# Down-projection units laid in pairs, the first four multiplied as two pairs of 256 columns

**Profiler page.** The page is one execution under the profiler, slowest core; times in us unless marked ns, Lnnn a source line. Parts: engine busy times, 40 slices in busy tenths (PEclk is TensorE's granted clock), DMA queues, the critical chain, the costliest instruction groups (busy, mean ns, idle before and its releaser), DMA issues.

```text
span 200.2 us, 2899 instructions; the slowest of 8 cores (197.0 to 200.2 us)
## 1 busy us (share of the span) xinstructions
PE 153.2 (77%) x1040; PEld 108.1 (54%) x1040; DVE 164.1 (82%) x264; ACT 110.3 (55%) x142; POOL 114.5 (57%) x105
## 2 busy tenths in 40 slices
PE   0369698459759599993039996979998945999994
PEld 0123483245724344442026984859977824889993
DVE  0466869999999995999899989497998889989353
ACT  2025054675406585009472999876385798707760
POOL 0010994009979079993528979698857903258800
PEclk9999889957979999999556997999999985699999
DMA  5899699593950499069805999985999751001032
GB/s 92 252 297 301 225 330 278 140 386 92 265 177 0 92 267 352 25 193 316 327 7 164 311 280 322 354 290 166 299 293 359 298 202 79 3 0 29 28 92 68
DMA packets 9469, 40.29 MB, mean 201 GB/s; under 512 B 1394, under 2 KB 3826, under 8 KB 5744
## 3 DMA queue, kind: packets, MB, share of 16 engines
q1 hardware_dynamic: 9456, 40.11, 63.3%
HBM read 37.49 MB, written 1.05 MB: 192 GB/s over the span
## 4 chain that ended last, share of the span: by engine, by line
DVE 40%; PE 28%; DMA 9%; ACT 7%; issue 6%; POOL 5%; SPq 5%; DVEq 0%; POOLq 0%; ACTq 0%
DVE am L785 14%; PE work L1301 12%; DMA raw<-in_wgu 9%; PE work L1270 7%; POOL stage L529 3%; DVE ws L802 3%; ACT wT L612 2%; PE work L1198 2%; PE work L1214 2%; DVE region L1026 2%; DVE region L999 2%; DVE region L868 2%; DVE M L863 1%; DVE region L883 1%; DVE M L871 1%
## 5 line engine op out<-in xcount | busy, mean ns | idle before, releaser
L785 DVE TENSOR_REDUCE am<-raw 128x2 f32<-128x2048 f32 (+2 forms) x28 | 67.0, 2394 | 4.4 <-DMA raw<-in_wgu 3.5
L529 POOL TENSOR_SCALAR stage<-raw,rw 128x1024 int8<-128x1024 f32 x43 | 47.5, 1120 | 33.8 <-DVE rw L808 29.4
L612 ACT ACTIVATE wT<-slots 128x2048 bf16<-128x2048 int8 (+1 forms) x22 | 39.6, 1835 | 15.9 <-PE slots L1139 12.0
L1270 PE MATMUL work<-region,wT 128*128 128x256 bf16 (+1 forms) x352 | 43.4, 283 | 1.0 <-ACT region L746 1.0
L1270 PEld LDWEIGHTS work<-region,wT 128*128 128x128 bf16 (+1 forms) x352 | 35.7, 102 | 6.9 <-ACT region L746 1.8
L1301 PE MATMUL work<-region 128*128 128x128 bf16 x352 | 26.0, 233 | 1.7 <-ACT region L759 1.7
L1157 PE MATMUL work<-region,const 128*128 128x512 f32 x28 | 17.9, 789 | 10.9 <-DVE region L825 8.3
L1301 PEld LDWEIGHTS work<-region 128*128 128x128 bf16 x352 | 22.9, 105 | 4.9 <-ACT region L759 2.4
L655 ACT ACTIVATE region<-work 128x512 f32<-128x512 f32 x18 | 10.5, 595 | 21.5 <-PE work L1157 17.9
L533 POOL TENSOR_SCALAR stage<-raw,rw 128x2560 int8<-128x2560 f32 x6 | 14.4, 2397 | 9.5 <-DVE rw L808 8.7
L1139 PE MATMUL slots<-ident,stage 128*128 128x128 f32 x86 | 14.5, 289 | 7.0 <-POOL stage L529 7.0
(11 more groups left out here) (112 smaller groups left out, 235.8 us busy)
## 6 DMA issues: line engine op xcount, KB each, us to landing
raw<-in_wgu SPq DMA_DIRECT2D x21, 1024.0 KB, 8.7
raw<-in_wd SPq DMA_DIRECT2D x6, 1376.0 KB, 8.2
region<-in_wd SPq DMA_DIRECT2D x2, 1376.0 KB, 10.4
region<-in_ctx SPq DMA_DIRECT2D x2, 512.0 KB, 9.9
xl<-in_x SPq DMA_DIRECT2D x4, 256.0 KB, 7.7
region<-region SPq DMA_DIRECT2D x4, 256.0 KB, 5.4
out<-xl SPq DMA_DIRECT2D x7, 128.0 KB, 1.8
region<-in_w_rms SPq DMA_DIRECT2D x1, 512.0 KB, 7.3
```

The costliest lines, as they stand in the source:

```text
L529: pool.tensor_scalar(to[:, g * D:(g + 1) * D], raw_gu(u)[:, g, :], rw[:, u, g:g + 1], 1.0, ALU.mult, ALU.mult).then_inc(rounded_by_pool, 1)
L612: act.activation(wT[:, u % WT_SLOTS].rearrange("p g (b e) n -> p (g b) e n", e=QUAD)[:, 0:blocks], slot_bytes(at, 0, blocks), ACT.Copy).th ...
L785: dve.tensor_reduce(am[:, u, 0:n], src, AX_X, ALU.max, apply_absolute_value=True).then_inc(row_max_done, 1)
L1270: mm = pe.matmul(bank[0:n, g * L:(g + 1) * L], w, qT[:, k, :], start=(k == 0), stop=(k == NK - 1))
```

**Old kernel.**

| | us |
|---|---|
| median of 3 runs (lowest to highest) | 206.19 (204.65 to 206.87) |
| the profiled execution, its time | 202.39 |
| its span on the slowest core (all cores 197.0 to 200.2) | 200.2 |
| TensorE busy | 153.2 |
| VectorE busy | 164.1 |
| ScalarE busy | 110.3 |
| GpSimd busy | 114.5 |

**Task.**

```python
def _quant_act(x):
    s = jnp.maximum(jnp.max(jnp.abs(x), axis=-1, keepdims=True) / 127, 1e-08)
    return jnp.clip(jnp.round(x / s), -127, 127), s
def _quant_w(W):
    ws = jnp.maximum(jnp.max(jnp.abs(W), axis=1, keepdims=True) / 127, 1e-08)
    return jnp.clip(jnp.round(W / ws), -127, 127), ws
q, s = _quant_act(rmsnorm(x) * rmsnorm_weight)
gate = einsum('td,id->ti', q, Wgq) * s * wsg.T
up = einsum('td,id->ti', q, Wuq) * s * wsu.T
q2, s2 = _quant_act(silu(gate) * up)
Wdq, wsd = _quant_w(Wd)
out = einsum('ti,di->td', q2, Wdq) * s2 * wsd.T
x = x + tanh(g_ffn) * out
```

**Modification.** The six slots of `wdT` become three of two units, with the two units' 128 columns side by side for each of the 22 contraction tiles. Units 0 and 1, and 2 and 3, form groups; a matmul of a group of two has 256 moving columns and writes 256 columns of one PSUM bank. Both groups are multiplied abreast as the pieces of activations come, and the last piece of `ROUNDED` is cut in two. The units 4 to 7 are groups of one and follow in the loop, which now runs over groups. `WORK`, the waits and the scaling count groups where they counted units.

```diff
--- before.py
+++ after.py
@@ -124,9 +124,11 @@
         TRANSPOSED += [("q", 0)]
     TRANSPOSED += [(_u, n) for n in range(banks_of(_u))]
 
-ABREAST = 3
+
+GROUPED = [(0, 1), (2, 3), (4,), (5,), (6,), (7,)]
+ABREAST = 2
 POOL_ADDS = 4
-ROWS_AT = NK - 2
+ROWS_AT = 4
 
 
 def _two(*names):
@@ -141,8 +143,8 @@
         + [("wf", 1, i) for i in range(4)] + [("agg", 0, 1), ("agg", 1, 0), ("agg", 1, 1)]
         + [("s",), None]
         + [("gu", i) for i in range(NI)]
-        + [("rows", 0), ("mx",), ("rb",)] + [("down", j) for j in range(ROWS_AT)]
-        + [("rows", 1)] + [("down", j) for j in range(ROWS_AT, NK)] + [("last",)])
+        + [("rows", 0), ("mx",), ("rb",)] + [("down", g) for g in range(ROWS_AT)]
+        + [("rows", 1)] + [("down", g) for g in range(ROWS_AT, len(GROUPED))] + [("last",)])
 
 
 def work_use(*name):
@@ -151,6 +153,11 @@
     return at % WORK_BANKS, sum(WORK[n] is not None for n in range(at % WORK_BANKS, at, WORK_BANKS))
 
 
+def group_of(j):
+
+    return next(g for g, units in enumerate(GROUPED) if j in units)
+
+
 def transposed_before(u, n):
 
     return TRANSPOSED.index((u, n))
@@ -169,7 +176,7 @@
 HALVED, HALF_AT = NI + 4, 9
 PARTS = [(0, I // 2), (I // 2, 3 * I // 4), (3 * I // 4, I)]
 
-ROUNDED = [(0, 0, 2), (0, 2, 8), (0, 8, 14), (0, 14, NI), (1, 0, 10), (1, 10, NI)]
+ROUNDED = [(0, 0, 2), (0, 2, 8), (0, 8, 14), (0, 14, NI), (1, 0, 10), (1, 10, 18), (1, 18, NI)]
 
 
 def rounded_before(u):
@@ -264,7 +271,7 @@
             return hid_pairs[:, i // 2, :, i % 2]
 
         q2 = part(NI * L // 2).bitcast(BF16).rearrange("p (n l) -> p n l", n=NI)
-        wdT = [part(NI * P // 2).bitcast(BF16).rearrange("p (n d) -> p n d", n=NI) for _ in range(WDT_SLOTS)]
+        wdT = [part(NI * P).bitcast(BF16).rearrange("p (n e d) -> p n e d", n=NI, e=2) for _ in range(WDT_SLOTS // 2)]
 
         U_room = part(max(NT * D, I))
         U = U_room[:, 0:NT * D].rearrange("p (t d) -> p t d", t=NT)
@@ -368,6 +375,16 @@
             words = hid_pairs[:, g0 // 2:g1 // 2, t * P:(t + 1) * P, :].bitcast(I16)
             return words.rearrange("p m l (e w) -> p m l e w", w=2)[:, :, :, :, 0]
 
+        def down_weights(j):
+
+            return wdT[j // 2 % len(wdT)][:, :, j % 2, :]
+
+        def down_columns(bank, j, t):
+
+            width = len(GROUPED[group_of(j)])
+            at = (t * width + j % width) * P
+            return bank[:, at:at + P]
+
         def table(first, j):
             return const[:, first + j * P:first + (j + 1) * P]
 
@@ -616,7 +633,7 @@
                 return slots[:, at % T_BANKS, b0:b1, :].bitcast(I8).rearrange("p b (n e) -> p b e n", e=QUAD)
 
             def empty_down_slots(u):
-                dst = wdT[(u - NI) % WDT_SLOTS]
+                dst = down_weights(u - NI)
                 quads = dst[:, 0:WD_QUADS * QUAD, :].rearrange("p (b e) n -> p b e n", e=QUAD)
                 at = transposed_before(u, 0)
                 act.wait_ge(slot_full, at + 1)
@@ -635,7 +652,7 @@
                         act.wait_ge(bank_full[b], n + 1)
                     j = u - NI
                     if j >= WDT_SLOTS:
-                        b, n = work_use("down", j - WDT_SLOTS)
+                        b, n = work_use("down", group_of(j - WDT_SLOTS))
                         act.wait_ge(bank_full[b], n + 1)
                     if u < NI:
                         empty_slot(u)
@@ -1075,7 +1092,7 @@
 
             def scale_down(j, t, bank):
 
-                dve.scalar_tensor_tensor(out=o[j % 2][:, t, :], in0=bank[:, t * P:(t + 1) * P],
+                dve.scalar_tensor_tensor(out=o[j % 2][:, t, :], in0=down_columns(bank, j, t),
                                          scalar=s2g[:, t:t + 1], in1=wsd_rows[:, j, :],
                                          op0=ALU.mult, op1=ALU.mult).then_inc(down_scaled, 1)
 
@@ -1086,7 +1103,8 @@
 
             for j in range(NK - 1):
                 weights(min(SCALED[-1] + 2 + j, UNITS))
-                bank = full(dve, "down", j)
+                units = GROUPED[group_of(j)]
+                bank = full(dve, "down", group_of(j))
                 wait_emptied(dve, "rows", 2 * j // NK)
                 if j >= 2:
 
@@ -1094,14 +1112,15 @@
                 for t in range(NT):
                     scale_down(j, t, bank)
                 dve.wait_ge(down_scaled, 2 * (j + 1))
-                dve.sem_inc(freed("down", j), 1)
+                if j == units[-1]:
+                    dve.sem_inc(freed("down", group_of(j)), 1)
                 if j >= POOL_ADDS:
 
                     dve.wait_ge(out_done, j)
                     add(j, 0, NT)
 
             dve.wait_ge(out_done, NK - 2)
-            for t, name in enumerate((("down", NK - 1), ("last",))):
+            for t, name in enumerate((("down", len(GROUPED) - 1), ("last",))):
                 scale_down(NK - 1, t, full(dve, *name))
                 dve.wait_ge(down_scaled, 2 * NK - 1 + t)
                 add(NK - 1, t, t + 1)
@@ -1293,13 +1312,16 @@
             pe.wait_ge(rounding_scale_done, 1)
             filled(spread(use("rb"), [to_bytes[:, t:t + 1] for t in range(NT)]), "rb")
 
-            def down(j, t, i0=0, i1=NI):
-
-                b, _ = work_use("down", j) if (j, t) != (NK - 1, NT - 1) else work_use("last")
+            def down(g, t, i0=0, i1=NI):
+
+                units = GROUPED[g]
+                j, width = units[0], len(units) * P
+                b, _ = work_use("down", g) if (j, t) != (NK - 1, NT - 1) else work_use("last")
                 for i in range(i0, i1):
                     n = rows(i)
-                    mm = pe.matmul(work[:, b, t * P:(t + 1) * P], q2[0:n, i, t * P:(t + 1) * P],
-                                   wdT[j % WDT_SLOTS][0:n, i, :], start=(i == 0), stop=(i == NI - 1))
+                    weights_of = wdT[j // 2 % len(wdT)][0:n, i, j % 2:j % 2 + len(units), :]
+                    mm = pe.matmul(work[:, b, t * width:(t + 1) * width], q2[0:n, i, t * P:(t + 1) * P],
+                                   weights_of, start=(i == 0), stop=(i == NI - 1))
                 return mm
 
             def down_words_there(j, n):
@@ -1307,28 +1329,29 @@
 
             for n, (t, i0, i1) in enumerate(ROUNDED):
                 pe.wait_ge(hidden_widened, n + 1)
-                for j in range(ABREAST):
+                for g in range(ABREAST):
                     if n == 0:
-                        use("down", j)
-                        down_words_there(j, 1)
-                    mm = down(j, t, i0, i1)
+                        use("down", g)
+                        down_words_there(GROUPED[g][-1], 1)
+                    mm = down(g, t, i0, i1)
                     if n == len(ROUNDED) - 1:
-                        filled(mm, "down", j)
-            for j in range(ABREAST, NK):
-                if j == ROWS_AT:
+                        filled(mm, "down", g)
+            for g in range(ABREAST, len(GROUPED)):
+                j, = GROUPED[g]
+                if g == ROWS_AT:
                     down_scales(1)
-                weights(min(SCALED[-1] + j - 2, UNITS))
-                use("down", j)
+                weights(min(SCALED[-1] + g - 1, UNITS))
+                use("down", g)
                 down_words_there(j, 0)
-                down(j, 0, 0, 4 * QUAD)
+                down(g, 0, 0, 4 * QUAD)
                 down_words_there(j, 1)
-                mm = down(j, 0, 4 * QUAD, NI)
+                mm = down(g, 0, 4 * QUAD, NI)
                 if j == NK - 1:
 
-                    filled(mm, "down", j)
+                    filled(mm, "down", g)
                     use("last")
-                mm = down(j, 1)
-                filled(mm, *(("down", j) if j < NK - 1 else ("last",)))
+                mm = down(g, 1)
+                filled(mm, *(("down", g) if j < NK - 1 else ("last",)))
 
 
 INPUTS = {"x": "x", "ctx": "ctx_4096", "g_x": "g_xattn", "g_f": "g_ffn", "w_rms": "L0_ffn_rmsnorm_weight",
```

**Estimate beforehand.** The prediction took TensorE to be the bound in the down projection at the end. It added 6.8 us of exposed widening, took off 1.8 us saved by the pairs, +5.0 us, and forecast 211.1 us, range 208.9 to 213.6.

**Outcome.** The edit cost 3.7% of the run time.

The changed kernel takes 212.71 us as the median of five runs (210.87 to 217.15), and the kernel before 206.19 us beside it (204.65 to 207.98, five runs). The ratio is 1.0369, with a 95% interval of 1.0246 to 1.0492: slower by about 7.6 us. The rows are of core 0 unless another is named.

What follows compares the result with a forecast made beforehand.

Steps and rivals of the forecast that it cites:

- The exposed widening: Units 4 to 7, transposes to first products: TensorE waits for ScalarE to empty the first bank, 1.7 us four times, 6.8 us.
- the last 0.8 us of the widening: Units 4 to 7: the rest of ScalarE's work, about 0.8 us, hides behind the unit's first 16 products.
- The saving of the pairs: First four units of the down projection: 88 matmuls of 256 columns replace 176 of 128, done 1.8 us sooner.
- The half clock: TensorE's last units: the extra holes may also bring the granted clock down, adding more time; no size given.
- The strongest way out that was named: Units 4 to 7: ScalarE's widening is nearly hidden after all, only the saving stays, 204.4 us; no separate chance given.
- slack: Down projection at the end: VectorE, ScalarE and GpSimd run beside TensorE with time to spare; no size given.

**Why the prediction was right in its cause and too small in its size.**

**The main cause, stated outright.** The change put each of the last four units' transposes directly ahead of that unit's own products, because the call that asks for them was rewritten from units to groups and lost its lead of one unit. ScalarE's widening, 1.88 us, then lies on TensorE's path four times. With only this lag put into the kernel before, and no pairs, the last stretch of TensorE's work (from the transposes that spread the rounding scales to its last matmul) grew from 30.7 to 38.4 us on cores at an undisturbed clock, 7.7 us. The changed kernel has the same four waits and a stretch of 37.2 us.

**The exposed widening: right in mechanism, too small by 0.9 us.** The prediction said that each of the last four units would wait for ScalarE, 1.7 us a unit, 6.8 us in all. It measured 1.89 us for a plain unit (2.71 us from transposes to products, in place of 0.82), and 7.7 us in all. The estimate added 0.69 us until ScalarE starts and 1.88 us of widening, and cut this 2.57 to 2.5; the trace has another 0.14 us from the end of the widening to the first product, 2.71 us together. That the last 0.8 us of the widening would hide was right: no second wait appears inside a unit's 44 matmuls.

**The saving of the pairs: right in sign, too large by 0.6 us.** The prediction said that four units multiplied as two pairs of 256 columns would be done 1.8 us sooner, pricing 44 matmuls of 128 columns at 65 ns and one of 256 at the 109 ns of the gate and up products. Measured in whole, the pairs save 1.2 us (37.2 against 38.4 us with the same holes in TensorE's work) or 1.1 us (30.8 against 31.9 us with no holes). The two prices are not of the same tiles. The 65 ns are a mean over a unit whose last contraction tile has 64 rows, not 128, and each matmul on such a tile cost about 0.21 us more at full clock; the 32 products of gate and up have no such tile. On tiles of 128 rows the matmuls of the pairs do start 109 ns apart, and those of 128 columns 56 ns apart, so there a pair gains 3 ns over its two halves. The 24 last matmuls of the pairs, two of them on such a tile, took 3.03 us, 126 ns each. Four single units have eight matmuls on the short tile and the pairs have four: that saves 4 x 0.21 = 0.84 us, and with 3 ns on each of some 60 to 70 others it makes 1.0 us, an estimate near the 1.1 to 1.2 measured. The prediction counted the short tile in its price for 128 columns and not in that for 256, and so left out 0.84 us that the pairs still pay. By the isolated-gap formula in the Trainium skill, page "TensorE: Matmul & The Clock Gate", section "Back-to-back issue gap", an estimate for 256 columns is 109 ns. The gate and up products and the pairs' matmuls on tiles of 128 rows agree with it.

**The half clock: named, but with no price in the sum.** The prediction said that the holes may bring the clock down, and added nothing for it. In a second profile of the changed kernel 5 of 32 units on three of eight cores took 4.4 to 4.5 us in place of 2.93, and the slowest core, which sets the time, had two of them, 3.1 us. With 24 extra matmuls, whose result is overwritten, put into each hole no unit did, and the slowest core's mean span fell from 209.3 to 207.5 us, of which about 0.3 us is the units' earlier start. So the half clock is worth some 1.1 to 1.5 us, an estimate from three and four executions. Any of eight cores can meet it, and the metric takes the worst one. That is why a chance on a single core becomes a term of the kernel.

**The sum.** Forecast were 6.8 - 1.8 = 5.0 us, and a time of 211.1 us. Measured are 7.7 - 1.2 = 6.5 us on cores at an undisturbed clock and some 1.1 to 1.5 us of half clock. Together these are 7.6 to 8.0 us, against 7.6 us by the ratio 1.0369. The median of 212.71 us lies within the predicted range, but 206.19 x 1.0369 = 213.8 us lies just above its upper end of 213.6. Three steps failed, all three toward too small a loss: the missing price of the clock (1.1 to 1.5 us), the exposed widening (0.9 us) and the saving (0.6 us).

**The strongest way out that was named,** that the widening would be nearly hidden, did not come: all four waits were there on all eight cores.

**What the prediction overlooked.** It gave VectorE and GpSimd slack. With four units abreast none is complete before the last piece, so VectorE waits for its first result (1.95 us on core 0 of the changed kernel). There this hides behind the four holes. With the transposes moved one unit ahead again it comes out as a wait of TensorE on GpSimd, 2.48 us, and the kernel took 207.57 us (ratio 1.0187). The wait is for GpSimd's rounding, which needs the row maxima that VectorE takes only after that result. Only with VectorE's maxima and GpSimd's rounding moved ahead too did the stretch come to 30.8 us.

**What to carry to other kernels.**

When a loop over units becomes a loop over groups, check how far ahead each engine's prefetch runs in units, not only that the waits are still correct: a lead of one unit hid 1.9 us of ScalarE a unit, and losing it cost 7.7 us where the wider matmuls gave 1.2. Finishing more units at once also starves the engine that consumes them, and its other duties then come late to somebody else. Price a hole in TensorE's work above its length when the slowest of eight cores is the metric. And before a mean per matmul is carried from one product to another, look whether both have the same tiles: one tile of 64 rows among 22 made the mean of 56 ns into 65.

**What the hardware showed that was not expected.**

Waits of under 2 us can be followed by half clock. After a wait of 1.73 us the granted clock fell from 1.00 to 0.50 (the 1.2 GHz level) about when TensorE began again, and 44 matmuls took 4.46 us in place of 2.93. In one profile it happened to 5 of 32 units behind waits of 1.73 to 1.79 us. On the undisturbed cores of two others it happened to 2 of 24 (the changed kernel's first profile) and to 2 of 16 (the lag without pairs). It happened to 7 of 8 units behind a wait of 2.48 us, and to none of 32 where 24 extra matmuls left only 0.30 to 0.36 us of each wait. In the profile of the kernel before, where TensorE ran on through this stretch, it happened to no unit. The Trainium skill, page "TensorE: Matmul & The Clock Gate", section "A second HAM failure mode: psum-queue depth-cycling", says that short idle times between groups of matmuls can make the clock swing between its two levels; these numbers agree.

A contraction tile of 64 rows costs far more than its rows. At full clock matmuls on tiles of 128 rows started 56 ns apart with 128 columns and 109 ns apart with 256, both bf16, but each one on a tile of 64 rows cost about 0.21 us more, with either width: 24 matmuls of 256 columns with two such tiles took 3.03 us, and 44 of 128 columns with two took 2.86. Why it does was not tried.
